# Second norm of the experts on VectorE, residual and scatters two slots earlier, and the attention's front norm from mean and root

## The chip, the cores and the metric

One core of a Trainium2 chip runs the whole program. Its engines work side by side and wait for each other by semaphores: TensorE (PE, matmuls and transposes; its weight loads are PEld), VectorE (DVE), ScalarE (ACT), GpSimd (POOL) and SyncE (SP, which issues most DMAs). Each engine takes its instructions strictly in order. The metric is the device time of one execution in microseconds. The shared data is in SBUF (128 partitions) and the matmuls write to PSUM, in eight banks.

## The reference

The input is x, 8 sequences of 1024 rows of 128 features. Two blocks follow each other, both with a layer norm before and after and a residual:

```python
x = x + _layernorm(_L0_attn_ref(_layernorm(x), ...))   # a selective scan (Mamba)
x = x + _layernorm(_L0_ffn_ref(_layernorm(x), ...))    # attention, then experts
```

The second block, with x' its normed input:

```python
y = _layer_norm(x + _mha(x, Wqkv, bqkv, Wo, bo), g1, be1)
z = _layer_norm(y + _moe(y, Wg, W1, b1, W2, b2), g2, be2)
return z
```

`_mha` is attention with 4 heads over the 8 sequences of a position, `_moe` sends each row to the one expert of 8 with the largest logit: `relu(y @ W1[e] + b1[e]) @ W2[e] + b2[e]`. So a row of the end result is `x + _layernorm(z)`: z has a norm with gain and offset, and then a second one without, whose result (x - mean) / root is added to the row of x. The attention's front norm is of the same plain kind: (x - mean) / root of the first block's output.

## The kernel before, in words

The program has three parts: the scan (up to about 830 us), the attention (16 groups of 4 x 128 rows), and the experts (71 tiles of 128 rows that all go to one expert, taken four at a time as 18 quads). Attention and experts are written as one order of slots. For each engine a loop goes through slots s and issues first what the attention has in slot s, then what the experts have in slot s - 65 (`OVERLAP`, line 1280). A group of the attention advances by one step a slot and a new group starts every four slots; a tile of the experts takes one slot, a quad four. `due(s, n)` gives the group or quad that has its step n in slot s. There is no planner: the order on each engine is the order of these lines, and whoever finds its semaphore unset stops its whole engine.

*Attention, front norm.* Rows are loaded to `xg` (two buffers). VectorE takes mean and variance (`b_stats`, slot -11, into `mv`), ScalarE the reciprocal root by a logarithm and an exponential (`b_root`, slot -10, into `rstd`), VectorE multiplies mean and root to a shift (`b_shift`, slot -9, helper line 1766, which the norm after the attention also uses for its own shift), and GpSimd applies x * root + shift in four instructions of 128x128 (`norm_part`, slot -6, line 2059). TensorE transposes the result. Groups 0 and 1 are prepared during the scan. At the end of a group's way GpSimd scatters its 4 x 128 rows to the regions of the experts (`scatter`, slots 21 to 24, line 2096, one indirect DMA for 128 rows).

*Experts.* SP loads the rows of a quad and the first weight of each tile. For tile t TensorE transposes the rows (line 2247), ScalarE copies the transpose (line 2303), TensorE makes the hidden layer (line 2259), ScalarE applies the relu (line 2310), TensorE sums the second layer into a bank shared by the quad's tiles (lines 2279 and 2283). ScalarE's copies and relus stand in the path of TensorE.

The steps of quad q, with its slots counted from its first tile: GpSimd scales the rows by the gain (slot 3, line 2444, `rows_scaled`); VectorE adds the experts' result (`add_rows`, slot 6, line 2371) and takes statistics a (slot 6, lines 2350 and 2357); ScalarE makes root a (slot 7, lines 2317 and 2319); VectorE centres and weighs (slot 7, line 2381) and makes z (slot 8, line 2391) and statistics b (slot 9); ScalarE makes root b (slot 10); VectorE makes the shift (slot 11, line 2364); ScalarE applies it to two tiles in slot 11 and two in slot 12 (`norm_b`, line 2327, into `z_out`); VectorE copies the row numbers and adds the rows of x (slot 13, lines 2404 and 2405, into `res`); GpSimd scatters the four tiles to the output (slots 13 to 16, line 2431, one indirect DMA each).

Within a slot VectorE's order is: shift, residual, z, addition with statistics a, centring, statistics b. So in time VectorE runs addition(q), statistics a(q), shift(q-1), centring(q), z(q), residual(q-1), statistics b(q), addition(q+1). GpSimd runs scatters 0 and 1 of a quad, the scaling of rows for a later one, scatters 2 and 3.

## Time and profile before

| | |
|---|---|
| median of three runs | 1174.84 us (1172.99 to 1175.82) |
| profiled execution | 1174.93 us, its span 1173.2 us |
| busy over the span | PE 1061.0 us, DVE 1030.1, ACT 977.4, POOL 939.9 |
| mean granted clock of TensorE | 0.976 |
| scatters to the output (line 2431) | 71, 986 ns each |
| scatters to the experts (line 2096) | 64, 997 ns each |

The span is the time from the first to the last instruction. A row of the trace's list in order of time gives start, length, engine, line, what is written and read, how many instructions were merged, and in brackets the idle time of the engine just before with what ended it; "issue" stands for nothing that the trace shows. A row of groups by line gives busy time, mean length of one in ns, and idle time ahead. The granted clock is a share of TensorE's full 2.4 GHz.

### The profile page before, as it was taken

To read this page: it belongs to the slowest core of one execution; us is meant where nothing else is said; L and a number is where in the kernel's file an instruction comes from. 1 tells how busy PE (TensorE), PEld (TensorE's weight loads), DVE (VectorE), ACT (ScalarE), POOL (GpSimd) and SP (SyncE) were. 2 spreads that over 40 slices of the span, in tenths; PEclk is the share of its full clock that TensorE was granted. 3 is DMA by queue.
4 is the path that set the end of the run, shared out by engine and by line. 5 is a ranking of instruction groups with operands and counts; after the bars stand their busy time and mean duration, and the time that the engine had idled before them with its cause. 6 is when DMAs were issued, how large, how long until landed. Compare 5 with 4: busy or idle time off the path is not lost. (4 is left out here: it accounts for less than half of the span.)

```text
span 1173.2 us, 25715 instructions
## 1 busy us (share of the span) xinstructions
PE 1061.0 (90%) x8364; PEld 888.6 (76%) x8364; DVE 1030.1 (88%) x1908; ACT 977.4 (83%) x2059; POOL 939.9 (80%) x718
## 2 busy tenths in 40 slices
PE   7799999899999999999999999879898887889991
PEld 3588888788878878788788887767666666879991
DVE  6899999899999999999999999997587886758884
ACT  3989999899999999999999999986488885546662
POOL 3699999799999999999899898977347875556655
PEclk9899999999999999999999999999799999989996
DMA  7533333243333433424334333343476657757650
GB/s 211 178 113 114 106 117 114 84 127 99 119 112 98 126 100 119 127 93 124 94 119 127 99 101 95 119 130 99 108 167 159 166 151 217 233 189 244 222 190 27
DMA packets 151746, 156.52 MB, mean 133 GB/s; under 512 B 47136, under 2 KB 97058, under 8 KB 151614
## 3 DMA queue, kind: packets, MB, share of 16 engines
q1 hardware_dynamic: 146270, 142.24, 40.7%
q0 software_dynamic: 5344, 12.63, 3.1%
q8 instruction: 69, 1.13, 0.4%
q14 instruction: 63, 0.52, 0.1%
HBM read 111.36 MB, written 23.20 MB: 115 GB/s over the span
## 5 line engine op out<-in xcount | busy, mean ns | idle before, releaser
L1151 POOL TENSOR_TENSOR cm<-rows_or_blocks 128x1024 f32<-128x1024 f32 x256 | 604.5, 2373 | 68.6 <-DVE rows_or_blocks L986 66.9
L986 DVE TENSOR_TENSOR_SCAN rows_or_blocks<-abuf,hstate,bank_pair 128x512 f32<-128x512 f32 x512 | 612.1, 1259 | 19.2 <-PE bank_pair L512 6.1
L535 PE MATMUL bank_pair<-ident,cm 128*128 128x128 f32 x2048 | 252.6, 273 | 1.2 <-POOL cm L1151 1.2
L535 PEld LDWEIGHTS bank_pair<-ident,cm 128*128 128x128 f32 x2048 | 229.6, 140 | 10.6 <-issue 8.5
L782 ACT ACTIVATE abuf<-xg_or_delta,aneg 128x512 f32<-128x512 f32 x256 | 166.7, 712 | 5.4 <-DVE xg_or_delta L966 2.8
L782 ACT ACTIVATE abuf<-delta,aneg 128x512 f32<-128x512 f32 x256 | 166.5, 714 | 5.2 <-DVE rows_or_blocks L986 5.2
L515 PE MATMUL bank_pair<-ident,ub 128*128 128x128 f32 x1024 | 135.2, 274 | 12.4 <-ACT ub L793 6.9
L515 PEld LDWEIGHTS bank_pair<-ident,ub 128*128 128x128 f32 x1024 | 116.8, 141 | 31.1 <-issue 20.5
L430 PE MATMUL bank_pair<-xnT,rows_or_blocks 128*128 128x512 f32 x256 | 124.1, 601 | 4.2 <-DVE xnT L959 2.2
L2431 POOL DMA_INDIRECT out<-res,tokens x71 | 70.0, 986 | 56.3 <-DVE res L2405 41.1
L793 ACT ACTIVATE ub<-vs_or_uT,bT 128x256 f32<-128x256 f32 x256 | 108.6, 497 | 0.2
L793 ACT ACTIVATE ub<-uT,bT 128x256 f32<-128x256 f32 x256 | 108.6, 498 | 0.1
L2096 POOL DMA_INDIRECT routed<-pk,desti x64 | 63.8, 997 | 27.4 <-issue 14.7
L2283 PE MATMUL bank_pair<-w,hT 128*128 x568 | 80.4, 285 | 2.0 <-ACT hT L2310 1.8
L2259 PE MATMUL bank_pair<-d_yT,w_of_tile 128*128 128x128 f32 x568 | 77.6, 281 | 2.1 <-issue 2.1
L2283 PEld LDWEIGHTS bank_pair<-w,hT 128*128 128x128 f32 x568 | 70.6, 195 | 3.7 <-issue 2.8
L2259 PEld LDWEIGHTS bank_pair<-d_yT,w_of_tile 128*128 128x128 f32 x568 | 71.4, 197 | 2.6 <-issue 2.5
L430 PEld LDWEIGHTS bank_pair<-xnT,rows_or_blocks 128*128 128x128 f32 x256 | 43.5, 193 | 31.8 <-issue 29.2
L2310 ACT ACTIVATE hT<-bank_pair 128x512 f32<-128x512 f32 x71 | 42.2, 595 | 28.9 <-PE bank_pair L2259 22.0
L497 PEld LDWEIGHTS bank_pair<-ident,bT 128*128 128x128 f32 x320 | 39.1, 138 | 34.1 <-issue 30.5
L512 PEld LDWEIGHTS bank_pair<-bdiag,uT 128*128 128x128 f32 x384 | 48.2, 196 | 13.8 <-issue 11.8
L512 PE MATMUL bank_pair<-bdiag,uT 128*128 128x128 f32 x384 | 51.4, 286 | 5.9 <-DVE rows_or_blocks L986 5.8
(300 smaller groups left out, 1936.3 us busy)
## 6 DMA issues: line engine op xcount, KB each, us to landing
rows_or_blocks<-c_rows SPq DMA_DIRECT2D x256, 256.0 KB, 3.2
w_of_tile<-w SPq DMA_DIRECT2D x71, 256.0 KB
rows_or_blocks<-routed SPq DMA_DIRECT2D x71, 128.5 KB
xT_and_rstd<-in_xt SPq DMA_DIRECT2D x16, 257.5 KB, 3.7
xres<-in_x SPq DMA_DIRECT2D x16, 256.0 KB, 4.1
x_rows<-x1t SPq DMA_DIRECT2D x16, 256.0 KB, 3.6
xg_or_delta<-x_rows SPq DMA_DIRECT2D x16, 256.0 KB
v_rows<-vs_or_uT SPq DMA_DIRECT2D x16, 256.0 KB
```

Source lines behind the costliest of these rows:

```text
L430: mm = pe.matmul(bank_xc(f, c)[:, :], w_tap[:, k, c * P:(c + 1) * P], xnT[:, parity(f), k:k + HALF], start=k == 0, stop=k == TAPS - 1)
L512: mm = pe.matmul(dst, uT[parity(g)][:, j, c * P:(c + 1) * P], bdiag[:, ring_of(g, n), j, :], start=True, stop=True)
L515: mm = pe.transpose(dst, ub[:, n // 2 % 2, j, c * P:(c + 1) * P], ident[:, :])
L535: mm = pe.matmul(ps_y[j // 2][:, (j % 2 * CH + c) * P:(j % 2 * CH + c + 1) * P], cm[:, n % CM_RING, c, j * P:(j + 1) * P], ident[:, :], is ...
L782: e = act.activation(abuf[:, n % RING, c, :], delta[parity(g)][:, c, :], ACT.Exp, scale=aneg[:, c, n:n + 1])
L793: i = act.activation(ub[:, n // 2 % 2, j, :], uT[parity(g)][:, j, :], ACT.Copy, scale=bT[:, parity(g), j, n:n + 1])
L986: dve.tensor_tensor_scan(hbuf[:, n % RING, c, :], abuf[:, n % RING, c, :], ps_bx[n % 2 * CH + c][:, :], hstate[:, bass.ds(g * (NST * CH) + ...
L1151: pool.tensor_tensor(cm[:, n % CM_RING, :, :], hbuf[:, n % RING, :, :], c, ALU.mult).then_inc(s_cm, 1)
L2096: pool.indirect_dma_start(out=routed[:, :], out_offset=bass.IndirectOffsetOnAxis(ap=desti[:, j % DEEP, i:i + 1], axis=0), in_=pk[:, j % DE ...
L2259: mm = pe.matmul(ps_h[t % 2][:, k * P:(k + 1) * P], w1[:, t % W1_RING, k * P:(k + 1) * P], yT[:, t % YT_RING, :], start=True, stop=True)
L2283: mm = pe.matmul(dst, hT[:, t % 2, k, :], w["w2"][:, bass.ds(e[t], 1), k, :].rearrange("p o d -> p (o d)"), start=False, stop=k == DF // P ...
L2431: pool.indirect_dma_start(out=out[:, :], out_offset=bass.IndirectOffsetOnAxis(ap=tokens[:, q % 2, i:i + 1], axis=0), in_=res[:, q % 2, i, ...
```

## The change

Experts: the shift and the ScalarE norm go; VectorE subtracts the mean and multiplies by the root in one instruction per tile, in slot 11, with the residual right behind it in the same slot; the scatters stand in slots 11 to 14; the rows are scaled in slot 2 into one of two buffers. `z_out` has one buffer. Attention: mean and variance have two buffers, the shift goes, and GpSimd subtracts the mean and multiplies by the root.

```diff
     def roots(groups):
-        return 2 * min(groups, 2) + 3 * max(groups - 2, 0)
+        return 2 * groups
...
         def b_stats(j):
             dve.wait_ge(S[f"xg_loaded{j % 2}"], 16 * (j // 2 + 1))
             dve.wait_ge(S["b_rstd"], roots(j))
-            stats(lambda i: xg[:, j % 2, i, :], stat, mv, S["b_stats"], j)
+            if j >= 4:
+                dve.wait_ge(S["b_normed"], j - 1)
+            stats(lambda i: xg[:, j % 2, i, :], stat, mean_var[:, j % 2], S["b_stats"], j)
...
-            for j in later(s, -9, 2):
-                b_shift(j)
...
-                a = pool.tensor_scalar(xn[:, j % 2, i, :], xg[:, j % 2, i, :], rstd[:, i:i + 1], shift[:, i:i + 1],
-                                       ALU.mult, ALU.add)
+                a = pool.tensor_scalar(xn[:, j % 2, i, :], xg[:, j % 2, i, :], mean_var[:, j % 2, i, 0:1], rstd[:, i:i + 1],
+                                       ALU.subtract, ALU.mult)
...
-    ROOT_STEPS = (2, 3)
+    ROOT_STEPS = (2, 2)
...
-    scaled = sb("rows_scaled", [P, 4, D])
+    scaled = sb("rows_scaled", [P, 2, 4, D])
-    z_out = sb("z_out", [P, 2, 4, D])
+    z_out = sb("z_out", [P, 4, D])
...
-        def norm_b(q, half):
-            if half == 0:
-                act.wait_ge(S["roots_b"], ROOT_STEPS[1] * (q + 1))
-                if q >= 2:
-                    act.wait_ge(S["res_ready"], 2 * (q - 1))
-            for i in range(2 * half, min(2 * half + 2, tiles_of(q))):
-                a = act.activation(z_out[:, q % 2, i, :], z[:, q % 2, i, :], ACT.Identity,
-                                   bias=shift[:, i:i + 1], scale=rstd[1][:, i:i + 1])
...
-            dve.scalar_tensor_tensor(out=shift[:, :], in0=mv_b[:, :, 0], scalar=-1.0, in1=rstd[1][:, :],
-                                     op0=ALU.mult, op1=ALU.mult).then_inc(S["roots_b"], 1)
...
+        def norm_b(q):
+            dve.wait_ge(S["roots_b"], ROOT_STEPS[1] * (q + 1))
+            for i in range(tiles_of(q)):
+                b = dve.tensor_scalar(z_out[:, i, :], z[:, q % 2, i, :], mv_b[:, i, 0:1], rstd[1][:, i:i + 1],
+                                      ALU.subtract, ALU.mult)
+            b.then_inc(S["z_out_ready"], 1)
...
             for q in due(s, 11):
-                less_mean(q)
-            for q in due(s, 13):
+                norm_b(q)
                 add_x1(q)
...
-                pool.wait_ge(S["stats_a"], STATS[0] * (q - 1) + 1)
+                if q >= 2:
+                    pool.wait_ge(S["stats_a"], STATS[0] * (q - 2) + 1)
...
-            for q in due(s, 3):
+            for q in due(s, 2):
                 scale_rows(q)
             for i in range(4):
-                for q in due(s, 13 + i):
+                for q in due(s, 11 + i):
                     scatter(q, i)
```

## Rows read from the trace of the kernel before

**Rows 1.** Busy time by stretch; columns in the first row.
```profile
core 0: us, PE busy (x) PEld busy (x) DVE busy (x) ACT busy (x) POOL busy (x), PEclk, DMA share, GB/s
910.00:920.00 10.00, 8.70 (x104) 6.09 (x104) 8.89 (x39) 8.79 (x20) 8.24 (x13) 1.00 0.73 172
1020.00:1040.00 20.00, 12.97 (x80) 12.05 (x79) 10.43 (x46) 6.55 (x20) 14.09 (x15) 0.77 0.59 199
1057.10:1143.30 86.20, 85.32 (x756) 84.03 (x757) 72.65 (x289) 57.47 (x168) 52.43 (x52) 1.00 0.64 220
```

**Rows 2.** In order of time, TensorE: transposes of tiles 19, 28, 42, 63 and 65.
```profile
1035.91 0.47 PE L2247 MATMUL bank_pair<-ident,rows_or_blocks 128*128 128x128 f32 x1 [5.29 <-issue]
...
1057.10 0.33 PE L2247 MATMUL bank_pair<-ident,rows_or_blocks 128*128 128x128 f32 x1 [0.50 <-DMA rows_or_blocks<-routed]
...
1086.25 0.27 PE L2247 MATMUL bank_pair<-ident,rows_or_blocks 128*128 128x128 f32 x1
...
1128.39 0.27 PE L2247 MATMUL bank_pair<-ident,rows_or_blocks 128*128 128x128 f32 x1
...
1133.22 0.33 PE L2247 MATMUL bank_pair<-ident,rows_or_blocks 128*128 128x128 f32 x1 [0.65 <-issue]
```

**Rows 3.** In order of time, 1129 to 1134 us: VectorE, GpSimd and ScalarE.
```profile
1129.92 1.73 DVE L2364 SCALAR_TENSOR_TENSOR d_shift_b<-d_mv_b,d_rstd_b 128x4 f32<-128x4 f32 x1
...
1130.42 1.21 POOL L2444 TENSOR_TENSOR rows_scaled<-rows_or_blocks,row_params 128x512 f32<-128x512 f32 x1
...
1131.58 1.13 DVE L2381 SCALAR_TENSOR_TENSOR zg<-rows_and_expert,d_mv_a,row_params 128x128 f32<-128x128 f32 x4
1131.69 0.88 ACT L2327 ACTIVATE z_out<-z,d_shift_b,d_rstd_b 128x128 f32<-128x128 f32 x2 [1.50 <-DVE d_shift_b L2364]
...
1132.90 0.26 ACT L2303 ACTIVATE d_yT<-bank_pair 128x128 f32<-128x128 f32 x1
```

**Rows 4.** Groups by line, 1057.1 to 1143.3 us: VectorE's shift and statistics, ScalarE's norm.
```profile
L2364 DVE SCALAR_TENSOR_TENSOR d_shift_b<-d_mv_b,d_rstd_b 128x4 f32<-128x4 f32 x10 | 11.6, 1160 | 0.0
L2350 DVE BATCH_NORM_STATS2 d_stat_b<-z 128x6 f32<-128x128 f32 x42 | 9.1, 280 | 0.0
...
L2327 ACT ACTIVATE z_out<-z,d_shift_b,d_rstd_b 128x128 f32<-128x128 f32 x42 | 18.3, 487 | 1.6 <-DVE d_shift_b L2364 1.5
```

**Rows 5.** One line, the whole span: the experts' shift, ns min/median/max, first and last start.
```profile
L2364 DVE SCALAR_TENSOR_TENSOR d_shift_b<-d_mv_b,d_rstd_b x18: 128/1128/1733, 1010.9 to 1158.0; 128x4 f32<-128x4 f32 x18
```

**Rows 6.** In order of time, the tail: VectorE for quads 16 and 17, GpSimd's scatters.
```profile
1144.35 0.66 DVE L2371 TENSOR_TENSOR rows_and_expert<-bank_pair,rows_scaled 128x512 f32<-128x512 f32 x1
...
1146.36 0.90 DVE L2364 SCALAR_TENSOR_TENSOR d_shift_b<-d_mv_b,d_rstd_b 128x4 f32<-128x4 f32 x1
...
1148.70 1.14 DVE L2391 SCALAR_TENSOR_TENSOR z<-zg,d_rstd_a,row_params 128x128 f32<-128x128 f32 x4 [0.39 <-ACT d_rstd_a L2319]
...
1151.74 0.52 DVE L2371 TENSOR_TENSOR rows_and_expert<-bank_pair,rows_scaled 128x384 f32<-128x384 f32 x1
...
1153.35 0.13 DVE L2364 SCALAR_TENSOR_TENSOR d_shift_b<-d_mv_b,d_rstd_b 128x4 f32<-128x4 f32 x1
...
1154.85 0.88 DVE L2391 SCALAR_TENSOR_TENSOR z<-zg,d_rstd_a,row_params 128x128 f32<-128x128 f32 x3 [0.50 <-ACT d_rstd_a L2319]
...
1155.72 0.68 DVE L2405 TENSOR_TENSOR res<-z_out,rows_or_blocks 128x512 f32<-128x512 f32 x1
...
1157.27 0.97 POOL L2431 DMA_INDIRECT out<-res,tokens  x1 [0.96 <-DVE res L2405]
...
1159.62 0.55 DVE L2405 TENSOR_TENSOR res<-z_out,rows_or_blocks 128x384 f32<-128x384 f32 x1
...
1162.60 0.97 POOL L2431 DMA_INDIRECT out<-res,tokens  x1 [0.30 <-issue]
```

**Rows 7.** One line, the whole span: both shifts of the attention, ns min/median/max.
```profile
L1766 DVE SCALAR_TENSOR_TENSOR b_shift<-b_mv,b_rstd x30: 128/158/1019, 831.6 to 1000.9; 128x4 f32<-128x4 f32 x30
```

**Rows 8.** In order of time, GpSimd: the last scatter of the routing.
```profile
1033.08 0.98 POOL L2096 DMA_INDIRECT routed<-pk,desti  x1 [0.31 <-DVE d_stat_a L2350]
```

More of the change, by code:

```diff
@@ L1301, in attention @@
               front["xn"].rearrange("p (a i d) -> p a i d", a=2, i=GT))
-    stat, mv, rstd, shift = (front[n] for n in ("stat", "mv", "rstd", "shift"))
+    stat, rstd = (front[n] for n in ("stat", "rstd"))
     xT = front["xT"][:, 0:GT * P]
@@ L1325, in attention @@
     gate = sb("gate_folded", [P, EXPERTS])
+    mean_var = sb("front_mean_var", [P, 2, GT, 2])
     gap = w["gap"]
@@ L1662, in b_root @@
             act.wait_ge(S["b_normed"], j)
-            root(rstd, mv[:, :, 1], S["b_rstd"], roots(j))
+            root(rstd, mean_var[:, j % 2, :, 1], S["b_rstd"], roots(j))
         def r1_root(j):
@@ L1767, in less_mean @@
                                      op0=ALU.mult, op1=ALU.mult).then_inc(s_out, 1)
-        def b_shift(j):
-            less_mean(shift, mv[:, :, 0], rstd, S["b_rstd"], roots(j), S["b_normed"], j)
         def r1_shift(j):
@@ L2145, in experts @@
     rstd = [sb(f"d_rstd_{c}", [P, 4]) for c in "ab"]
-    shift = sb("d_shift_b", [P, 4])
     names = """w1_loaded0 w1_loaded1 w1_loaded2 w1_loaded3 y_transposed yT_copied hidden_summed
@@ L2319, in root @@
             act.activation(rstd[n][:, :], rstd[n][:, :], ACT.Exp, scale=-0.5).then_inc(s_out, 1)
-        def norm_b(q, half):
-            if half == 0:
-                act.wait_ge(S["roots_b"], ROOT_STEPS[1] * (q + 1))
-                if q >= 2:
-                    act.wait_ge(S["res_ready"], 2 * (q - 1))
-            for i in range(2 * half, min(2 * half + 2, tiles_of(q))):
-                a = act.activation(z_out[:, q % 2, i, :], z[:, q % 2, i, :], ACT.Identity,
-                                   bias=shift[:, i:i + 1], scale=rstd[1][:, i:i + 1])
-            if half == 1:
-                a.then_inc(S["z_out_ready"], 1)
         def slot(s):
@@ L2336, in slot @@
                 relu(t)
-            for half in range(2):
-                for q in due(s, 11 + half):
-                    norm_b(q, half)
             for q in due(s, 7):
@@ L2358, in stats @@
             b.then_inc(s_bn, 1)
-        def less_mean(q):
-            dve.wait_ge(S["roots_b"], ROOT_STEPS[1] * q + 2)
-            if q >= 1:
-                dve.wait_ge(S["z_out_ready"], q)
-            dve.scalar_tensor_tensor(out=shift[:, :], in0=mv_b[:, :, 0], scalar=-1.0, in1=rstd[1][:, :],
-                                     op0=ALU.mult, op1=ALU.mult).then_inc(S["roots_b"], 1)
         def add_rows(q):
@@ L2371, in add_rows @@
             dve.tensor_tensor(summed[:, 0:n, :], ps_f[q % 3][:, 0:n * D].rearrange("p (i d) -> p i d", i=n),
-                              scaled[:, 0:n, :], ALU.add).then_inc(S["stats_a"], 1)
+                              scaled[:, q % 2, 0:n, :], ALU.add).then_inc(S["stats_a"], 1)
         def stats_a(q):
@@ L2404, in add_x1 @@
             dve.tensor_copy(tokens[:, q % 2, 0:n], rows[:, q % RINGS, 0:n, 2 * D].bitcast(I32)).then_inc(S["res_ready"], 1)
-            dve.tensor_tensor(res[:, q % 2, 0:n, :], z_out[:, q % 2, 0:n, :], rows[:, q % RINGS, 0:n, D:2 * D], ALU.add)\
+            dve.tensor_tensor(res[:, q % 2, 0:n, :], z_out[:, 0:n, :], rows[:, q % RINGS, 0:n, D:2 * D], ALU.add)\
                .then_inc(S["res_ready"], 1)
@@ L2442, in scale_rows @@
                 pool.wait_ge(s_rows[q % 4], 16 * sum(tiles_of(r) for r in range(q % 4 or 4, q + 1, 4)))
-                pool.wait_ge(S["stats_a"], STATS[0] * (q - 1) + 1)
-            pool.tensor_tensor(scaled[:, 0:n, :], rows[:, q % RINGS, 0:n, 0:D],
+                if q >= 2:
+                    pool.wait_ge(S["stats_a"], STATS[0] * (q - 2) + 1)
+            pool.tensor_tensor(scaled[:, q % 2, 0:n, :], rows[:, q % RINGS, 0:n, 0:D],
                                w["rows"][:, 1, :].unsqueeze(1).broadcast_to([P, n, D]), ALU.mult)\
```

## Prediction

> **What bounds the kernel now.** I read the busy time by stretch first, then the order of TensorE's instructions, then the tail. The kernel has three stretches that the diff touches, and each has another limit.
>
> In the attention (910 to 920 us) TensorE, VectorE and ScalarE are all near 8.8 of 10 us busy [rows 1], so no one of them is the bound alone. In the overlap of attention and experts TensorE falls to 12.97 of 20 us at a granted clock of 0.77 [rows 1]: one pause of 5.29 us, ended by nothing that the trace names, stands in it [rows 2]. From 1057.1 us on, TensorE is the bound: 85.32 of 86.20 us at a granted clock of 1.00, while VectorE has 72.65 and ScalarE 57.47 [rows 1]. Two undisturbed transposes, 21 tiles apart, give 42.14 / 21 = 2.007 us a tile [rows 2]. The 42 tiles of that stretch need 42 x 2.007 = 84.3 us, so 1.9 us are lost there. The last 25 us have no TensorE work: VectorE brings quads 16 and 17 through two norms, and GpSimd then issues the scatters that end the kernel [rows 6].
>
> So a gain can come from three places only: the 1.9 us, the tail, and what the overlap happens to do. Work taken off ScalarE or VectorE elsewhere is hidden.
>
> The 1.9 us have a visible cause. At 1129.92 VectorE's shift needs 1.73 us and ends with GpSimd's scaling of rows; ScalarE waits 1.50 us for it in the middle of its queue, the copy of the next transposed tile is late (1132.90), and TensorE pauses 0.65 us [rows 2, 3].
>
> **The change part by part.** *Experts, the shift (18 removed).* One takes 1.160 us in the PE stretch [rows 4] and 0.128 us at the least [rows 5]. The difference is waiting: in [rows 3] it ends where GpSimd's tensor_tensor ends. Per quad VectorE is rid of 1.16 us.
>
> The Trainium skill, "SBUF — State Buffer", "SBUF: two separate sides", says that VectorE and GpSimd share one port pair under an exclusive lock, which a two-input VectorE instruction takes against a GpSimd one that reads SBUF; the held shift agrees.
>
> *Experts, the norm (71 ScalarE activations to 71 VectorE tensor_scalar).* ScalarE loses 0.487 us x 4 [rows 4], 18.3 us in the PE stretch, and its wait for the shift. VectorE gains four instructions 128x128 a quad. No such row exists. From below, the 128x4 shift at 0.128 us [rows 5]; from above, the two-input form at 1.13 / 4 = 0.283 us [rows 3]. The nearest in shape and inputs is the bn_stats, 9.1 / 42 = 0.217 us apart [rows 4]. I take 0.20, so 0.80 us a quad, plus 0.1 us for the semaphore ahead of the residual. VectorE's account a quad is then -1.16 + 0.90 = -0.26 us, between -0.55 and +0.07. It also loses waits on ScalarE, for instance 0.39 and 0.50 us ahead of z in the tail [rows 6], because root a now has the norm and the residual of the quad before to hide under. VectorE had 72.65 of 86.20 us, so its cover holds.
>
> By the skill, "VectorE: DVE Perf Modes", "The TRN2 errata", such an instruction in the doubled fp32 rate would cost an estimated (58 + 64) / 0.96 = 127 ns; the tail below would then gain 0.6 us more.
>
> *The PE stretch.* With ScalarE at (57.47 - 18.3) of 86.2 us and no wait for VectorE inside its queue except the two roots, the pauses that it gives TensorE go. Next late would be the roots' waits: root b has VectorE's statistics as input, and these come earlier by the same 0.26 us. Of the 1.9 us I take 1.6 (0.5 to 1.9). TensorE's own 2.007 us a tile doesn't move.
>
> *The residual and the scatters, two slots earlier.* The add waits for the norm just ahead of it on the same engine; queued behind are the centring and z of the next quad, which wait 0.9 + 0.8 us longer, and for them waits ScalarE's root b; that is the slack just counted. The 71 scatters are GpSimd's. In slots 76 to 84 they alternate with the last scatters of the routing, and two slots mean up to three more of them ahead, 3 x (0.97 + 0.30) = 3.8 us. The last routed scatter started at 1033.08 [rows 8], and what needs it, the rows for the tile at 1057.10 (TensorE waits 0.50 us for them there [rows 2]), has some 20 us of cover. Cost 0; if the cover were gone, 3.8 us. SP's queue is not reordered.
>
> *Scaling of rows (18 moved one slot, two buffers).* It waits for the addition of two quads before instead of one, so it can only start earlier, by 1.2 us of GpSimd work that now falls on other VectorE instructions. If it falls on the new norm or on z, it may hold them as it held the shift, by up to 1.73 us [rows 3]; the statistics (one input, 0.217 us apart on average in [rows 4]) show no such hold. I take 0 and keep 1.03 us (1.16 - 0.13) a quad for a rival.
>
> *The tail.* Old order: addition of quad 17 at 1151.74, statistics, then from 1153.35 shift, centring, a wait of 0.50, z, and only at 1155.72 the residual of quad 16: 2.37 us. New order: norm and residual stand right behind the statistics, 0.90 us. Gain 1.47. Before that, VectorE between 1144.35 and 1151.74 loses the shift of 0.90 and the wait of 0.39, and gains 0.90: 0.39. And VectorE starts these quads less late, since each quad before costs it 0.26 less and its waits go; as its surplus on TensorE is then about 1.2 us a quad, I put half of that, 0.6, as an estimate. Scatter of quad 16 at 1157.27 - 2.46 = 1154.8 [rows 6]. Quad 17 follows through GpSimd, whose last group started at 1162.60, 5.33 us behind: 1160.1. Is its residual there? VectorE ends the old residual of quad 16 at about 1156.3 and starts that of quad 17 at 1159.62 [rows 6], 3.3 us later, with 1.3 us of three activations in it; new, from 1154.0: centring and z 1.8, statistics and roots 1.7, norm 0.7, residual 0.6 gives 1158.8, and 0.9 us to the scatter 1159.7. So GpSimd still ends it, with 0.4 us to spare. Tail gain 2.4 us, from 1.3 (0.283 us an instruction, nothing for the earlier start) to 3.1 (0.128).
>
> *Attention front (14 shifts removed, GpSimd's norm from mean and root).* The 30 shifts on this line last 0.128 / 0.158 / 1.019 us (least, median, most), and they are of both norms [rows 7]; 14 go: 14 x 0.158 = 2.2 us of VectorE. GpSimd's four instructions keep count, shape and number of scalars; their changed operation I price at 0. GpSimd starts a shift earlier where it waited for it. As TensorE is held by ScalarE's copies as much as by VectorE there, most is hidden: 0.5 us, from 0 to 2.2. The added wait of the statistics (from group 4 on, for the norm of two groups before) finds a norm issued four slots earlier; queued behind it on VectorE is that slot's other work. Cost 0; without that cover, one norm of GpSimd, under 2 us.
>
> *Overlap.* The pauses there (5.29 us) are ended by nothing that the trace names, so I can't say that the diff moves them: 0, with -5.3 to +4 for the range.
>
> **Sum.** 0.5 + 0 + 1.6 + 2.4 = 4.5 us. The profiled execution took 1174.93 us (span 1173.2 and 1.7 around it); the median of three runs is 1174.84, so no correction is due. 1174.93 - 4.5 = **1170.4 us**.
>
> **Rivals.**
> 1. *Hidden.* The PE stretch gains 0.5, the attention 0, and only the tail's sure part of 1.3 counts: 1173.1 us, up to 1174.9. For it: TensorE is 99% busy there, and its pauses named in [rows 2, 3] are few. Against it: the late copy at 1132.90 is plainly ScalarE's queue.
> 2. *VectorE held (slower).* GpSimd's scaling of rows now meets the norm or z, and each quad pays 1.03 us for it besides the 0.80; the point from which it decides is a VectorE cycle over 4 x 2.007 = 8.03 us. Its cycle today: 72.65 us over 86.2 / 8.03 = 10.7 quads is 6.8 busy, and with an estimated 0.1 us at each of six gaps between dependent instructions 7.4; with +0.07 (upper bound of the norm) and 1.03 it is 8.5, 0.5 over. Ten quads bring 5 us, and the tail keeps 1.3: 1174.93 + 5 - 1.3 = 1178.6 us. For it: [rows 3] show such a hold of 1.73 us. Against it: in the new order the scaling follows three scatters, 4.4 us behind the residual, where VectorE has the next addition and its statistics.
>  The skill's page "SBUF — State Buffer", "Who interferes with whom", counts tensor_scalar among the instructions that can take the pair, so that scatters, whose descriptors GpSimd writes, could be held too. That would add 4 x 0.2 us a quad to GpSimd by the rows above; it has 52.43 of 86.20 us [rows 1] and would stay covered, but in the tail it is late work.
> 3. *Overlap shrinks or grows.* The 5.29 us pause goes: 1170.4 - 5.3 = 1165.1. Or another comes: 1170.4 + 4 = 1174.4. For it: it stands in the stretch where the change begins to reorder ScalarE and GpSimd. Against: a pause that no engine's work ends need not care.
> 4. *The change doesn't do what it says:* the norm in slot 11 waits for root b, and the residual isn't earlier. Then the tail gains 0.9 at most: 1172 us, inside rival 1.
>
> **How the numbers follow.** Forecast (1168 to 1172.4) 0.52; rivals 1 and 4, 0.20; rival 2, 0.10; rival 3 shrinking 0.10, growing 0.08. A measurement of this kernel tells about 0.2% (2.35 us) from no change. Faster by more than that: 0.52 + 0.08 + 0.10 + 0.02 = 0.72. Within: 0.12 + 0.03 = 0.15. Slower: 0.10 + 0.03 = 0.13. The range takes in both sides of rival 3 and rival 1, and leaves out rival 2 and the far end: 1164.8 to 1175.8.
>
> **What would show it.** In the profile after: four VectorE tensor_scalar a quad at 0.13 to 0.28 us apart; no ScalarE idle time ended by VectorE's shift; the transposes from 1057 on at 2.007 us a tile with under 0.5 us lost; the first scatter of quad 16 under 4.5 us after the addition of quad 17 (now 1157.27 - 1151.74 = 5.53), and the last group of scatters back to back. Wrong: VectorE instructions of 1 us and more in each quad, TensorE pauses ended by ScalarE's copies, or scatters of over 1.5 us. The forecast fails without any of that if the pause near 1031 us changes its length.

## The result, and the profile after

The kernel after takes 1188.69 us (median of 10 runs, 1181.89 to 1191.39) beside 1175.73 us of the kernel before (median of 10, 1172.99 to 1177.81): the ratio is 1.0102 with a 95% interval of 1.0082 to 1.0122. It is slower by 12 us going by the ratio (the medians stand 13 us apart), where 1170.4 us was predicted and 1175.8 us was the upper end of the range. Its profiled execution took 1186.71 us, with a span of 1184.7 us (before 1174.93 and 1173.2).

The starts of TensorE's transposes say where the time went. Against [rows 2] the transpose of tile 28 starts at 1064.27 instead of 1057.10 us, 7.2 later, and all of that is there already at tile 0 (988.35, before 981.29). From tile 28 to the last one, tile 70, it took 90.96 us instead of 86.21: 4.7 more. From there to the end of the span 29.5 us instead of 29.9: 0.4 less. So 7.1 us are lost in the attention, nothing on balance in the overlap, 4.7 us in the PE stretch, and the tail gives back 0.4 of the 2.4 it was to bring.

Busy time by stretch in the kernel after, one stretch of the attention and the PE stretch (what the prediction calls so: from tile 28 to tile 70, where TensorE was the bound); the columns are those of [rows 1]:

```profile
921.00:931.00 10.00, 7.80 (x98) 5.43 (x99) 9.09 (x34) 8.18 (x18) 8.23 (x12) 1.00 0.58 153
1064.30:1155.20 90.90, 86.44 (x758) 84.01 (x756) 76.18 (x326) 42.44 (x125) 53.88 (x52) 1.00 0.62 207
```

In the attention TensorE and ScalarE fall (8.70 to 7.80, 8.79 to 8.18), while GpSimd stays at 8.2 of 10 us. In the PE stretch ScalarE is rid of 15 us, as the change intends; yet TensorE takes 4.7 us longer for the same 42 tiles at a granted clock of 1.00.

*The attention.* GpSimd in order of time, the kernel before and then the kernel after; one period of a group, from norm to norm:

```profile
916.69 1.75 POOL L2059 TENSOR_SCALAR xn_or_u<-xg_or_delta,b_rstd,b_shift 128x128 f32<-128x128 f32 x4
...
922.74 1.29 POOL L2069 TENSOR_TENSOR xb<-xn_or_u,row_params 128x512 f32<-128x512 f32 x1
...
925.00 0.99 POOL L2096 DMA_INDIRECT routed<-pk,desti  x1 [0.84 <-POOL pk L2086]
926.04 1.75 POOL L2059 TENSOR_SCALAR xn_or_u<-xg_or_delta,b_rstd,b_shift 128x128 f32<-128x128 f32 x4
```

```profile
929.48 3.13 POOL L2057 TENSOR_SCALAR xn_or_u<-xg_or_delta,front_mean_var,b_rstd 128x128 f32<-128x128 f32 x4
...
933.30 1.09 POOL L2094 DMA_INDIRECT routed<-pk,desti  x1 [0.16 <-issue]
934.70 0.96 POOL L2094 DMA_INDIRECT routed<-pk,desti  x1 [0.30 <-issue]
935.96 0.96 POOL L2094 DMA_INDIRECT routed<-pk,desti  x1 [0.30 <-issue]
936.95 1.27 POOL L2067 TENSOR_TENSOR xb<-xn_or_u,row_params 128x512 f32<-128x512 f32 x1
...
939.20 0.99 POOL L2094 DMA_INDIRECT routed<-pk,desti  x1 [0.84 <-POOL pk L2084]
940.24 3.13 POOL L2057 TENSOR_SCALAR xn_or_u<-xg_or_delta,front_mean_var,b_rstd 128x128 f32<-128x128 f32 x4
```

Before, the period is 926.04 - 916.69 = 9.35 us; after, 940.24 - 929.48 = 10.76. The four norm instructions grew from 1.75 to 3.13 us, that is by 1.38 of the 1.41 us. GpSimd's only idle times in either period are the 0.15 to 0.84 us ahead of its own scatters, which nobody else ends: a queue that is never waiting for another engine is the bound, though it is busy for only 8.2 of 10 us.

*The PE stretch.* What ScalarE waited for from 1064.3 to 1155.2 us (line, releaser, us in total, times, longest):

```profile
ACT d_yT L2300 <- remote: 15.2, 6, 3.0
ACT hT L2307 <- PE bank_pair L2256: 13.9, 22, 1.3
ACT d_yT L2300 <- PE bank_pair L2244: 10.1, 14, 2.0
```

and the same waits of TensorE:

```profile
PE bank_pair L2244 <- ACT d_yT L2300: 3.5, 5, 0.9
PE bank_pair L2244 <- issue: 0.8, 2, 0.6
```

ScalarE's queue is emptier, and still its copy of the transpose comes too late for TensorE: of its waiting, 15.2 us have no releaser that the trace could name ("remote"), an entry that the kernel before does not have in this stretch. One such quad in order of time, TensorE, GpSimd, VectorE and ScalarE:

```profile
1092.86 1.03 POOL L2413 DMA_INDIRECT out<-res,tokens  x1 [2.43 <-DVE res L2388]
...
1094.20 0.98 POOL L2413 DMA_INDIRECT out<-res,tokens  x1 [0.30 <-issue]
...
1095.19 0.27 PE L2244 MATMUL bank_pair<-ident,rows_or_blocks 128*128 128x128 f32 x1
...
1095.48 0.98 POOL L2413 DMA_INDIRECT out<-res,tokens  x1 [0.30 <-issue]
...
1096.45 1.23 POOL L2427 TENSOR_TENSOR rows_scaled<-rows_or_blocks,row_params 128x512 f32<-128x512 f32 x1
...
1097.56 0.69 DVE L2347 TENSOR_TENSOR rows_and_expert<-bank_pair,rows_scaled 128x512 f32<-128x512 f32 x1 [1.86 <-PE bank_pair L2280]
1097.60 0.28 ACT L2300 ACTIVATE d_yT<-bank_pair 128x128 f32<-128x128 f32 x1 [1.92 <-remote]
...
1097.93 0.33 PE L2244 MATMUL bank_pair<-ident,rows_or_blocks 128*128 128x128 f32 x1 [0.56 <-issue]
```

The transpose of tile 42 ends at 1095.46. ScalarE is idle, but its copy starts only at 1097.60, 2.1 us later (0.04 us where nothing is in the way: 0.31 from start to start). The signal of TensorE is late, and not ScalarE: VectorE's addition, which waits for TensorE's sums, starts within 0.04 us of the copy, after idling for 1.86 us. The signals come 1.1 us after the last of three scatters that GpSimd issued back to back. It is the same tile in nearly every quad, 4q+2: of the eleven copies of such tiles from 30 to 70 nine start 0.85 to 2.45 us late, the copies of tiles 4q and 4q+1 on time.

### The profile page after: what moved, and what is told of

Read it like the earlier page. It is cut to its first block and busy times, and to the rows that moved or that the text cites. A ratio compares the mean times of both kernels' runs of the same rounds, so it can differ in the third digit from the quotient of the medians.

```text
span 1184.7 us, 25635 instructions
## 1 busy us (share of the span) xinstructions
PE 1061.4 (90%) x8364; PEld 887.1 (75%) x8364; DVE 1048.3 (88%) x1947; ACT 951.5 (80%) x1988; POOL 959.7 (81%) x718
## 5 line engine op out<-in xcount | busy, mean ns | idle before, releaser
L2300 ACT ACTIVATE d_yT<-bank_pair 128x128 f32<-128x128 f32 x71 | 19.4, 273 | 58.7 <-remote 31.2
```

## The experiments

In all runs the first columns to look at are the same three: the period of GpSimd's norm in the attention, the copies that start over 0.5 us late while ScalarE is idle (tiles 28 to 70; the start behind that of the transpose, less 0.31 us, with ScalarE idle for over 0.3 us ahead of it), and the time between the transposes of tiles 28 and 70. Ratios are to the kernel before on the same chip; the runs stand on several chips, where before took 1174.80 to 1177.20 us, so a ratio does not follow from the column of medians. The last three columns come from one profiled execution each.

| run | median us | ratio, 95% interval | period of a group | late copies: number, mean, most, us | tiles 28 to 70 |
|---|---|---|---|---|---|
| before | 1175.73 | | 9.35 | 11, 0.93, 1.35 | 86.21 |
| after | 1188.69 | 1.0102 (1.0082 to 1.0122) | 10.76 | 11, 1.72, 2.45 | 90.96 |
| attention alone | 1184.50 | 1.0056 (1.0039 to 1.0074) | 10.75 | 15, 1.11, 1.50 | 86.32 |
| experts alone | 1187.01 | 1.0099 (1.0076 to 1.0121) | 9.35 | 9, 1.85, 2.58 | 91.72 |
| addition for subtraction | 1175.45 | 0.9992 (0.9978 to 1.0007) | 9.38 | 15, 1.01, 1.41 | 86.62 |
| norm only, old slots | 1174.44 | 1.0001 (0.9988 to 1.0013) | 9.34 | 14, 0.91, 1.39 | 85.61 |
| scaling in slot 1 | 1174.48 | 0.9997 (0.9978 to 1.0016) | 9.35 | 14, 1.08, 1.50 | 85.78 |
| scaling in slot 3 | 1203.07 | 1.0246 (1.0223 to 1.0269) | 9.34 | 10, 2.22, 3.67 | 105.19 |
| one scatter | 1175.67 | one execution | 9.33 | none | 95.38 |
| scaling in parts, early | 1176.84 | 1.0010 (0.9999 to 1.0020) | 9.33 | none | 84.67 |
| whole, scaling in slot 1 | 1182.25 | 1.0061 (1.0040 to 1.0082) | 10.76 | 14, 1.12, 1.63 | 85.91 |

**The two halves.** Each half of the diff alone on the kernel before.

> Only the attention's part of the change; the experts as before. Theory G (GpSimd bounds the attention: its chain per group has no idle time but its own issue gaps, 9.35 us before, and the four norm instructions grow from 0.446 to 0.786 us each): the transposes of the experts' first tiles come about 7 us later, group period 10.7 us, kernel about 7 us slower (1181 to 1184 us). Rival V (VectorE is the bound and only the held hot_h of 2.00 us costs): the same sign, but the period would follow VectorE's busy time and GpSimd would show idle time ended by VectorE. Rival: the loss comes only with the experts' reordered queue, then within 2 us of before.

> Only the experts' part of the change; the attention as before. Theory S (three scatters of GpSimd back to back hold TensorE's signals for about 2 us in each quad, so the copy of tile 4q+2 starts 2 us late): pauses of 0.4 to 1.1 us at the tile behind it in most quads, 4 to 5 us lost after tile 28, 0.4 to 1 us gained in the tail; 1177 to 1180 us. Rival (the loss after tile 28 is a late effect of the slower attention): no pauses, 1173 to 1175 us.

Both halves are slower. The attention's half has the period of 10.75 us and its first tile 7.3 us late, with GpSimd's queue as dense as after. The experts' half has a period of 9.35 and loses 5.5 us between tiles 28 and 70, so its loss is not a late effect of the attention. Its total of 11 us is more than was expected: its profiled execution (span 1181.6) accounts for 8.4 us, 3.1 of them by tile 28. Those 3.1 are no effect of the edit that the runs can show: the first tile comes 150.75 us after GpSimd's first norm, and 147.2 to 149.1 us in before and six other runs with the same attention. The halves don't add up: 0.56 and 0.99% alone, 1.02% together. In its profile the attention's half also takes 3.1 us longer from tile 0 to 28 (78.9 us instead of 75.8), which the whole change does not (75.9). So the signs and places of the two losses are shown, their sizes to about 3 us.

**The price of GpSimd's operation.** A fifth tensor_scalar a group, with the pair of operations going round:

```diff
...
+            pool.tensor_scalar(spare[:, j % 4, :], xg[:, j % 2, 0, :], rstd[:, 0:1], shift[:, 0:1], *PAIRS[j % 4])
```

with PAIRS = mult-add, add-mult, subtract-mult, mult-subtract.

> The kernel before with one more GpSimd tensor_scalar of 128x128 per group of the attention into an unused tile; its pair of operations goes round: mult-add, add-mult, subtract-mult, mult-subtract. Prices: if the cost hangs on the subtraction, 0.45, 0.45, 0.78, 0.78 us; if on the order (multiplication second), 0.45, 0.78, 0.78, 0.45. Theory G: each extra instruction lengthens the period of its group by its own length, some 10 groups x 0.45 to 0.79, the first tile of the experts 5 to 7 us later. Rival V: VectorE's cycle is the bound and hides them, under 2 us.

The extra instruction in order of time, for groups 10 to 13, which have the pairs subtract-mult, mult-subtract, mult-add, add-mult:

```profile
905.02 0.81 POOL L2060 TENSOR_SCALAR spare<-xg_or_delta,b_rstd,b_shift 128x128 f32<-128x128 f32 x1
915.22 0.80 POOL L2060 TENSOR_SCALAR spare<-xg_or_delta,b_rstd,b_shift 128x128 f32<-128x128 f32 x1
925.39 0.46 POOL L2060 TENSOR_SCALAR spare<-xg_or_delta,b_rstd,b_shift 128x128 f32<-128x128 f32 x1
935.19 0.45 POOL L2060 TENSOR_SCALAR spare<-xg_or_delta,b_rstd,b_shift 128x128 f32<-128x128 f32 x1
```

The subtraction costs, wherever it stands: 0.80 us against 0.45. The group with the 0.80 has a period of 10.15 to 10.20, that with the 0.45 one of 9.80: each extra instruction lengthens the 9.35 by its own length, as a bound must. The first tile came 3.3 us later, less than the 5 to 7 expected, as a period of 12.45 us that the profile of before has among its 9.35 is missing here; the whole took 1.0012 (0.9995 to 1.0029).

The attention's half once more, with an addition in place of the subtraction:

```diff
-                                       ALU.subtract, ALU.mult)
+                                       ALU.add, ALU.mult)
```

> Only the attention's part of the change, but GpSimd adds the mean instead of subtracting it (so the norm has the wrong sign of the mean and the output is another). If the subtraction carries the loss (0.80 us an instruction with it, 0.45 with an addition): the period per group is back at 9.35 us, the first tile of the experts within 1.5 us of before, kernel 1174 to 1178 us. If the shift's absence has a part of its own (VectorE's hot_h held for 2 us): the period stays over 10 us.

GpSimd's norm by line, first after, then this run (instructions, ns least/median/most, first and last start):

```profile
L2057 POOL TENSOR_SCALAR xn_or_u<-xg_or_delta,front_mean_var,b_rstd x56: 782/789/825, 833.6 to 964.1; 128x128 f32<-128x128 f32 x56
```

```profile
L2057 POOL TENSOR_SCALAR xn_or_u<-xg_or_delta,front_mean_var,b_rstd x56: 439/447/581, 833.0 to 950.6; 128x128 f32<-128x128 f32 x56
```

With 447 ns the loss is gone: period 9.38, ratio 0.9992. So the subtraction carries it all, and VectorE's hot_h, an instruction that lasts up to 2.01 us in the kernel after (0.54 in this run), is a consequence and no cause. From GpSimd's first norm to its last it takes 116.3 us here, 120.3 before and 128.6 with the subtraction (attention alone): the price is 12.3 us. Of the 4.0 us below before, 3.1 are the period of 12.45 us among its 9.35, which is missing in the run with the extra norm too, where the shift stays; so what the missing shift is worth is not shown. This run loses 2.7 us again from tile 0 to 28 (78.5 us, before 75.8).

**GpSimd's queue, relieved.** The row numbers of a group copied a slot earlier, so that the first scatter need not wait 0.84 us behind them:

```diff
...
+            for j in due(s, 20):
+                ids_due(j)
...
```

> The kernel before with GpSimd's copy of the row numbers into the packed rows (128x4) one slot earlier, ahead of the last scatter of the group before, instead of right ahead of the first scatter, which waits 0.84 us there, 0.54 more than the other scatters. Theory G: the chain per group falls from 9.35 to 8.8 us until another engine bounds it (ScalarE 9.1 of 10 us busy, VectorE 8.9): 2 to 6 us faster. Rival V: no change within 1 us.

Not faster: 1.0018 (1.0003 to 1.0034). Some periods fell to 8.94 and 9.08 us, others rose to 11.05 and 11.61. What GpSimd waited for from 910 to 957 us:

```profile
POOL xb L2069 <- DVE r L1822: 7.1, 3, 3.1
```

Before, it waits for no engine there. VectorE, whose r is waited for, itself waits 2.31 us for a product that TensorE ended at 938.11; the wait goes through three scatters (937.52 to 941.16; the copy of the row numbers, 0.20 us, stands between the second and the third) and 0.8 us beyond. The expectation missed this: relieved, the queue runs into the held signals.

**Which part of the experts' edit.** First the norm on VectorE with everything else in its old slots (residual 13, scatters 13 to 16, scaling 3); then the whole edit with only the scaling moved, to slot 1 and to slot 3:

```diff
-            for q in due(s, 2):
+            for q in due(s, 1):    # the other run: 3
                 scale_rows(q)
```

> Before with one part of the experts' edit: the second norm on VectorE in slot 11, but residual (slot 13), scatters (13 to 16) and scaling of rows (slot 3, so between the second and third scatter of a quad) where they stood. Theory S (three scatters back to back on GpSimd hold TensorE's signals until some 0.7 us after the last of them; two hold them too shortly to stop TensorE): tile 70 within 1 us of before measured from tile 28 (86.2 us), no TensorE pauses of 0.4 to 1.1 us per quad; kernel 1173 to 1177 us. Rival N (VectorE's longer cycle through its norm is what makes TensorE wait): pauses as with the whole edit, tiles 28 to 70 in 91 us, 1178 to 1182 us.

> The experts' edit whole, with the scaling of rows in slot 1 instead of 2, so that it stands between the second and the third scatter of a quad. Theory S: the trains are two and two scatters, the copy of each quad is about 1 us late instead of 2, TensorE's pauses go: tiles 28 to 70 in 86 to 87 us instead of 91.7. Rival N (VectorE's cycle): still 91 us. Rival Z (the scaling, a two-input instruction on GpSimd, holds the signals itself): a lag of the same 2 us, only in another place.

> The experts' edit whole, with the scaling of rows in slot 3, ahead of the first scatter, where GpSimd only waits for the residual: four scatters of a quad back to back. Theory S: the signals are held for one scatter more, about 1.3 us, so TensorE loses about 1.3 us more in most quads: tiles 28 to 70 in 98 to 104 us, kernel 10 us slower than with the scaling in slot 2. Rival Z (the scaling itself holds them): the lag goes, as nothing of TensorE's is due while GpSimd scales there; 86 to 88 us.

The norm on VectorE costs nothing by itself (85.61 us for the stretch). With the scaling between the second and third scatter the stretch takes 85.78, with it behind the third 91.72, with it ahead of all four 105.19. What ScalarE waited for there, in the run with four scatters in a row:

```profile
ACT d_yT L2302 <- remote: 23.4, 8, 4.2
ACT hT L2309 <- PE bank_pair L2258: 21.6, 25, 3.4
```

The copies grow later with the length of the train, as scatters directly behind each other are called here: 0.9 to 1.1 us on the mean for two scatters, 1.7 to 1.85 for three, 2.2 (3.67 at most) for four. The rival that the scaling itself holds the signals falls: with slot 3 it stands ahead of all four scatters, and the copies are latest. Slot 1 is not free, though: from tile 0 to 28 it takes 79.6 us instead of 75.8, which is more than its tail gains (28.2 instead of 29.9).

**Without the scatters.** Only the first scatter of each quad, so that this kernel leaves out three quarters of the output rows:

```diff
...
-            if i < tiles_of(q):
+            if i == 0:
```

> The experts' edit whole, but only the first of the four scatters of each quad is issued (three quarters of the output rows are left out). Theory S: no lag of more than 0.5 us at any copy after tile 28, no pauses, tiles 28 to 70 in 84.3 to 85 us. Rivals N and Z: lag and pauses stay, over 89 us.

Half right. No copy is late behind an idle ScalarE; but the stretch takes 95.38 us, by another wait. VectorE's z by group, and then ScalarE's waits, 1049.7 to 1145.1 us:

```profile
L2369 DVE SCALAR_TENSOR_TENSOR z<-zg,d_rstd_a,row_params 128x128 f32<-128x128 f32 x40 | 26.9, 730 | 1.3 <-issue 0.4
```

```profile
ACT d_rstd_b L2316 <- DVE d_mv_b L2342: 23.2, 10, 2.6
ACT hT L2309 <- PE bank_pair L2258: 12.9, 21, 0.6
ACT d_rstd_a L2316 <- DVE d_mv_a L2342: 9.1, 11, 1.2
```

With two scatters gone from ahead of it, the scaling starts 1.97 us behind the residual instead of 4.46, right onto z: 730 ns an instruction instead of 346. VectorE is busy for 89.58 of 95.38 us, root b is late by 2.3 us, and ScalarE with it. This is the second rival of the prediction, in an order that the change doesn't have. The overlap shows the reverse: tiles 12 to 28 take 35.7 us instead of 45.05, so some 9 us of TensorE's pauses there are scatters' as well.

**Trains of one.** The scaling in four parts, one ahead of each scatter, in slots 2 to 5, and then in slots -1 to 2:

```diff
...
             for i in range(4):
+                for q in due(s, 2 + i):    # the other run: i - 1
+                    scale_rows(q, i)
                 for q in due(s, 11 + i):
                     scatter(q, i)
```

> The experts' edit whole, with the scaling of rows cut into four instructions of one tile each, one ahead of each scatter (slots 2 to 5), so that no two scatters of a quad follow each other directly. Theory S with release after each scatter: no copy over 0.5 us late behind a held signal, TensorE 84.3 to 85.5 us from tile 28 to 70, and shorter pauses in the overlap; kernel 1168 to 1173 us. If the gap of some 0.6 us between two scatters is too short for the signals to come through, the train is four long as with the scaling in slot 3: 1195 us and more.

> The experts' edit whole, the scaling of rows in four instructions as before, but three slots earlier (slots -1 to 2), each ahead of one scatter. Theory: signals come through between the scatters and VectorE's addition no longer waits for the last part: tiles 28 to 70 in 84.5 to 87 us, kernel 1170 to 1176 us. If z or the norm of VectorE is held by the four parts instead (by 0.2 to 0.4 us each), ScalarE's roots come late and the stretch takes 88 us and more.

In slots 2 to 5: 1.0125 (1.0093 to 1.0158), tiles 28 to 70 in 100.68 us, but not by held signals. VectorE's addition waits for the last part, which stands behind the third scatter, which waits for VectorE's residual (VectorE's waits, 1057.92 to 1158.61 us):

```profile
DVE rows_and_expert L2349 <- POOL rows_scaled L2431: 15.8, 10, 1.8
```

Three slots earlier that wait is gone, no copy from tile 28 on is late, and TensorE has no gap (busy by stretch, columns of [rows 1]):

```profile
1059.24:1143.91 84.67, 84.67 (x758) 83.76 (x757) 79.05 (x315) 43.89 (x127) 60.32 (x82) 1.00 0.66 222
```

84.67 us for 42 tiles is 2.016 us a tile, beside the 2.007 of an undisturbed TensorE. The kernel gains nothing by it (1.0010): tiles 12 to 28 take 47.5 us instead of 45.05, and the tail 31.1 instead of 29.9, as VectorE (79.05 of 84.67 us busy) now starts the addition of quad 16 2.9 us behind the last transpose instead of 1.0.

In the overlap of this run the parts between the scatters did not help. The routing's scatters come in between, so that two follow each other, then a part of 0.41 to 0.65 us, then two again. TensorE, GpSimd and ScalarE in order of time:

```profile
1019.93 0.27 PE L2246 MATMUL bank_pair<-ident,rows_or_blocks 128*128 128x128 f32 x1
...
1021.34 0.96 POOL L2096 DMA_INDIRECT routed<-pk,desti  x1 [0.30 <-issue]
1022.32 0.65 POOL L2431 TENSOR_TENSOR rows_scaled<-rows_or_blocks,row_params 128x128 f32<-128x128 f32 x1
...
1027.14 0.28 ACT L2302 ACTIVATE d_yT<-bank_pair 128x128 f32<-128x128 f32 x1 [4.58 <-remote]
```

The copy of tile 16 is 6.9 us late, and two such parts did not let its signal through; that of tile 19 is 6.6 us late. So the number of scatters directly behind each other tells the delay from tile 28 on, but it is not the whole rule.

**Towards a faster kernel.** In the kernel before, GpSimd's attention work laid out anew: norm in two halves, logits and row numbers ahead of the scatter of slot 23, so that two scatters follow each other at most.

```diff
...
-            for j in later(s, -6, 2):
-                norm_part(j)
-            for j in due(s, 14):
+            for half in range(2):
+                for j in later(s, half - 6, 2):
+                    norm_part(j, half)
+            for j in due(s, 15):
                 scale_logits(j)
+            for j in due(s, 19):
+                ids_due(j)
```

> Before with GpSimd's work of the attention laid out anew: half of the norm ahead of the scatter of slot 22, the other half, the logits and the row numbers of the next group ahead of that of slot 23, so that two scatters at most follow each other, and without the 0.54 us of extra wait ahead of the first one. Theory S: where the row numbers alone were moved, the gain was eaten by signals held through three scatters (GpSimd itself waited up to 3.06 us for VectorE's r); now the period falls from 9.35 to 8.6 to 9.1 us, first tile of the experts 3 to 7 us earlier, kernel 1168 to 1173 us. Rival (GpSimd is not what sets the period once its own wait is gone, but VectorE and ScalarE with 8.3 to 8.6 us of work per group and their waits): within 2 us of before.

> As the run with GpSimd's work laid out anew, but the row numbers copied where they were, right ahead of the first scatter. Theory G: GpSimd's own chain is still 9.35 us per group, so the period stays 9.35 and the first tile of the experts within 1.5 us of before. Rival: the shorter trains alone bring the gain, 3 us and more.

The layout takes 1172.67 us, ratio 0.9959 (0.9941 to 0.9977), with a period of 8.99 to 9.43 us. With the row numbers in their old place it is 0.9990 (0.9969 to 1.0011), at 9.35. The gain is small, and its profiled execution doesn't show where it comes from: of 2.9 us in the span 2.1 lie ahead of the first norm, where nothing was changed.

> The new layout of GpSimd's attention work together with the experts' edit with its scaling in slot 1. If both causes are gone: the gain of the layout (about 5 us) and the tail of the experts' edit (1 to 2 us) add: 1168 to 1172 us. If the overlap's pauses take the tail's gain: as the layout alone, 1172 to 1174 us.

> The new layout of GpSimd's attention work together with the experts' edit with its scaling in four early parts. If the parts let the signals through and hold nothing of VectorE: 1165 to 1171 us; otherwise as the run with the experts' part alone less some 5 us.

> The new layout of GpSimd's attention work, and the experts as before (norm on ScalarE), but from quad 8 on the scaling of rows in four parts of one tile each, one ahead of each scatter. Theory: behind the overlap no signal is held, tiles 42 to 70 in 56.2 to 56.5 us instead of 57.1, so up to 1 us beyond the layout alone: 1170 to 1173 us beside 1176 of before. If VectorE, which then has to follow a faster TensorE with the shift held by the parts, ends later by as much: as the layout alone.

The gains don't add up. With the scaling in slot 1 the two together take 0.9991 (0.9968 to 1.0014), with early parts 1.0006 (0.9988 to 1.0024), and with parts from quad 8 on and the old norm 0.9971 (0.9949 to 0.9993), which is no better than the layout alone, though its tiles 42 to 70 take the expected 56.2 us. (These two are the only kernels here that are faster than before.) Single scatters did not let every signal through: with early parts four copies from tile 28 on are 0.6 to 1.3 us late, with parts from quad 8 on three behind single scatters are 0.85 to 0.9 us late. In the first two the stretch is short (86.0 and 85.7 us), but the overlap longer: from tile 0 to 28 it takes 81.7 and 80.8 us instead of 75.8. There two streams of scatters, the routing's and the output's, alternate, and every shift of a slot makes other trains of them; which order is good there was not found.

**The whole, with one line changed back.**

> The whole change, with the scaling of rows in slot 1 instead of 2. If the subtraction and the train of three scatters are the whole loss: the attention's 7 us stay, the experts' loss goes: tiles 28 to 70 in 85.5 to 87 us, kernel 1179 to 1184 us (after 1188.7). If the two parts of the change cost something only together: 1186 us and more.

1182.25 us, 1.0061 (1.0040 to 1.0082); tiles 28 to 70 in 85.91 us. The attention's loss stays, that of the PE stretch goes, and the tail takes 28.4 us instead of 29.5. Against that tiles 0 to 28 take 80.2 us instead of 75.9, as with slot 1 in the experts alone. What is left, 0.61%, is as much as the attention's half costs alone (0.56%). So the subtraction and the place of the scaling account for the change's loss, with the overlap as a part that moves by 4 us and is not understood.

## Why the prediction was wrong

It named the places right (attention, PE stretch, tail) and the sign wrong in two of them.

1. *Attention, +0.5: wrong.* The step that failed is "their changed operation I price at 0". Count, shape and number of scalars stayed, but the subtraction took 0.789 us an instruction and not 0.447: 4 x 0.34 = 1.37 us a group. A second step let that through: "no one of them is the bound alone", read from busy shares [rows 1]. GpSimd's 8.24 of 10 us looked like the engine with the most slack; its idle time was its own issue time, and the period of 9.35 us was its queue's. Against the right engine it is 9 groups at the bound x 1.37 = 12 us; some 4 come back (addition for subtraction: 116.3 us from the first norm to the last instead of 120.3), of which the shift's own share, put at 0 to 2.2 from [rows 7], is not shown. The added wait of the statistics cost nothing, as predicted (addition for subtraction: 0.9992).

2. *PE stretch, 1.6 us gained: wrong, 4.7 lost.* The step that failed is "Cost 0" for the residual and the scatters moved, and "I take 0" for the scaling. It counted GpSimd's time and asked who needs the scatters' data, and it even used the new order, three scatters and then the scaling, as an argument against its second rival. It did not ask what a longer train does to others. The runs show trains of one, two, three and four scatters with copies late by nothing (two runs; in two others a few by 0.6 to 1.3 us), 0.9 to 1.1, 1.7 to 1.85 and 2.2 us in the mean, and with the same VectorE norm the stretch at 84.67, 85.78, 91.72 and 105.19 us. The trace of before held the hint: the pause of 5.29 us [rows 2], "ended by nothing that the trace names", lies behind seven scatters in a row, from this one to that of [rows 8]:

```profile
1025.27 1.05 POOL L2096 DMA_INDIRECT routed<-pk,desti  x1 [0.84 <-issue]
...
1028.40 0.33 PE L2247 MATMUL bank_pair<-ident,rows_or_blocks 128*128 128x128 f32 x1
...
1035.58 0.28 ACT L2303 ACTIVATE d_yT<-bank_pair 128x128 f32<-128x128 f32 x1 [7.81 <-remote]
```

ScalarE, idle for 7.81 us, copies this transpose 6.9 us late, and TensorE goes on 0.33 us behind that. The pause was set aside because "a pause that no engine's work ends need not care". "Nothing that the trace names" was a signal that had been sent and not yet seen. The cause that was put forward, the late copy at 1132.90 [rows 3], is real, but the pauses of that kind are few.

3. *VectorE's norm at 0.20 us: a size off.* By group, 1064.3 to 1155.2 us, the row that took the place of the shift's and ScalarE's in [rows 4]:

```profile
L2378 DVE TENSOR_SCALAR z_out<-z,d_mv_b,d_rstd_b 128x128 f32<-128x128 f32 x43 | 12.2, 352 | 1.3 <-ACT d_rstd_b L2316 0.9 <-ACT d_rstd_b L2314 0.4
```

Four take 1.08 us where they run through, 0.27 apart: near the upper bound of 0.283, and far from the 127 ns that the prediction gives as an estimate for the doubled rate. VectorE kept its slack in the PE stretch all the same; norm and old slots gave 1.0001.

4. *Tail, 2.4 us gained: 0.4 measured.* VectorE and the first scatter of quad 16 in the tail of after:

```profile
1164.23 0.52 DVE L2347 TENSOR_TENSOR rows_and_expert<-bank_pair,rows_scaled 128x384 f32<-128x384 f32 x1
...
1165.85 1.15 DVE L2378 TENSOR_SCALAR z_out<-z,d_mv_b,d_rstd_b 128x128 f32<-128x128 f32 x4
...
1167.11 0.68 DVE L2388 TENSOR_TENSOR res<-z_out,rows_or_blocks 128x512 f32<-128x512 f32 x1
...
1168.67 0.98 POOL L2413 DMA_INDIRECT out<-res,tokens  x1 [2.29 <-DVE res L2388]
```

From the addition of quad 17 to the first scatter it takes 4.44 us; under 4.5 was forecast, against 5.53 in [rows 6]. That part was right, 1.1 us, and the last seven scatters stand back to back as forecast. But the addition itself comes 9.0 us behind the last transpose instead of 8.4. The term "VectorE starts these quads less late", 0.6, came as 0.15: the addition of quad 16 starts 0.89 us behind the last transpose instead of 1.04. The 0.39 to be saved between the two additions became a loss of 0.72 (8.11 us instead of 7.39), for the 4 norms and a wait of 0.46 us for root b are longer than the shift and the wait that they replace. With the scaling in slot 1 the addition of quad 17 comes after 7.8 us, and the tail is 28.2 us long: 1.7 gained.

5. *Overlap, 0: right in sum* (tiles 12 to 28 in 45.2 instead of 45.05 us), but by luck. Before, one copy is 6.9 us late there, behind seven scatters; after, three are 3.2 to 4.9 us late, each behind five. The change did move these pauses, and they came to the same sum.

6. *Second rival, VectorE held by the scaling: not what happened,* but a real mechanism, shown where three scatters were left out. The Trainium skill, "SBUF — State Buffer", "SBUF: two separate sides", says that a VectorE instruction with two SBUF inputs and a GpSimd instruction that reads SBUF shut each other out; the hold of z there, 730 against 346 ns, agrees, as the held shift did. The scatters, which the rival had lengthened by 0.2 us, take 1.00 us in the PE stretch of after and 0.98 before.

What stays open is what in a scatter holds TensorE's signals, and why signals in the overlap were held through other work of GpSimd. The Trainium skill, "DMA: Bandwidth & Descriptors", "SWDGE vs HWDGE vs iDMA", says that GpSimd writes the descriptors of its transfers into SBUF by program; no run here shows whether that writing is what stands in the signals' way. It also stays open how the overlap's two streams of scatters should be laid.

## What to carry to other kernels

An engine whose idle time is all its own issue time is the bound, whatever its busy share says: measure the period of its queue before anything is put on it, and take a changed operation as unpriced until a row shows that very operation. When transfers of GpSimd move, write down its new order and count how many stand back to back; put other work between them, look whose signals are due there, and measure again, as this helped behind tile 28 and not in the overlap. A pause "ended by nothing" is a finding to be explained, most of all where the change reorders what runs beside it.

## What the runs showed of the hardware

- GpSimd's tensor_scalar on 128x128 f32 with two per-partition scalars takes 0.45 us for mult-add and add-mult, 0.79 to 0.81 us for subtract-mult and mult-subtract.
- Signals of TensorE reach ScalarE and VectorE late while GpSimd issues indirect scatters (0.97 us each, 0.30 apart) directly behind each other. ScalarE's copies from tile 28 on were late by about 1 us in the mean with two, 1.7 to 1.85 with three, 2.2 with four (3.67 at most), and 6.9 us behind seven in the overlap. Most came 0.5 to 1.2 us after the last one, some inside the train.
- With one scatter a quad (some 9 us) no copy from tile 28 on was late. With a GpSimd instruction of 0.42 us and more between any two scatters none was late in two runs, and three and four copies by 0.6 to 1.3 us in two others; in the overlap such an instruction (0.41 us and more) behind every second scatter left copies 6.6 and 6.9 us late.
- VectorE's tensor_scalar of the same shape runs 0.27 us apart in the kernel after, where GpSimd's scaling falls on one of 71.
